# Row scores as four row tiles of 154 columns in four banks, with the keys split by parity

## The chip, the cores and the metric

The kernel runs on one core of a Trainium2 chip. The metric is the device time of one execution in microseconds. "Before" is the kernel without the change, "after" the kernel with it.

## The reference

The program is one transformer layer in float32 over `x` (4 batches of 1024 rows, 256 wide) and a context of 77 rows per batch:

```python
qh = (q @ Wq + bq).reshape(B, S, H, D_K).transpose(0, 2, 1, 3)   # q = layernorm(x), 16 heads of 16
kh = k @ Wk + bk                                                 # one key head for all heads
vh = v @ Wv + bv
scores = jnp.einsum('bhqd,bkd->bhqk', qh, kh) / jnp.sqrt(jnp.float32(D_K))
p = jax.nn.softmax(scores, axis=-1)
out = jnp.einsum('bhqk,bkd->bhqd', p, vh)
x = x + out.transpose(0, 2, 1, 3).reshape(B, S, H * D_K) @ Wo + bo
h = jax.nn.relu(layernorm(x) @ W1 + b1)                          # 1024 wide
x = x + h @ W2 + b2
```

## The kernel before

The 4096 rows are worked off in eight blocks of 512 (`NBLK`), a block in four parts of 128 rows (`NT`). Step `i` does the attention of block `i` and, from step 1 on (`ffn`), the feed-forward part of block `i - 1` between it; after step 7 the feed-forward part of block 7 follows alone. Every engine has its instructions written out in order by hand (`step` in each engine's function), and waits on semaphores. Most matmul operands are of the reduced float32 type (F32R), split in a high and a low part; `mm3` multiplies high by high, low by high and high by low.

The softmax needs the maximum of each row of scores before the exponentials. The maxima come from approximate scores of the high parts alone: `row_scores(u)` (L244), for unit `u = 4 * half + tile`; a half is 8 of the 16 heads, so a unit is 128 rows by 8 heads by 77 keys. The query block `qT[:, HI, hf, rows]` (128 features by 128 rows) is the stationary operand, `k_diag` the moving one. The 128 features are four groups of 32 (`PAIRS`), each holding an even and an odd head of 16 features (`PARS`). `k_diag[:, par]` has, for each of the four groups, the 77 keys' features where the group and the parity match and zeros elsewhere: 308 columns. So a unit is two full-array matmuls of 308 columns, one for each parity, into two of the four banks of `s_ps`; even units use banks 0 and 1, odd units banks 2 and 3. VectorE's `maximum(i, k)` (L593) reduces the 616 columns to 8 maxima.

In TensorE's `step` (L318) unit `k + 2` of the row scores follows hidden-layer group `k` (`ffn_in`, six matmuls of 512 columns), and waits for the maximum of unit `k`, which frees its banks. Units 0 and 1 belong to the step before: `scores_0(i + 1)` stands after the transposes of the second layer norm and ahead of the last output group `ffn_out(3)` (24 matmuls of 256 columns); it waits for the high part of the first query half (`q_hi`) and the diagonal keys (`kd_ready`). `scores_1(i + 1)` stands after `ffn_out(3)` and waits for the low parts of both halves (`q_lo`), because the second query half is computed in banks 2 and 3 (`query_bank`) and VectorE's `query_low` (L588) reads them there.

After unit 7 the maxima are transposed and the exact scores are computed keys by rows (`column_scores`, L259): four row tiles of 32 features side by side in the array, stationary `k_par[rows, a, par]` (77 columns), moving `qT[rows, b, hf]` (512 columns), into all four banks. `k_par` has the keys of all four groups with the other parity's features zero. ScalarE takes the exponential of the four banks at once (L467), and `values` (L277) multiplies them with the values in four column tiles.

GpSimd makes `k_diag` (`keys_diagonal`, L730, after unit 7's scores) and `k_par` (`keys_by_parity`, L739, after the last column scores) for the next step, besides `hidden_low` (L754, the low part of the hidden layer) and sums with a bias (`plus_row`). SyncE's queue loads the next block of x once `plus_row` has read the current one, and stores results.

Step 0 has no feed-forward work: there `row_scores` units follow one another on TensorE with nothing between but their waits, and `keep_warm` (L382) issues matmuls whose results nobody reads.

Of the kernel before, what the change touches and what calls it, by code (L numbers as in the profile page):

```python
# [5 lines left out]
F32R = mybir.dt.float32r  # L6
ALU = mybir.AluOpType
# [3 lines left out]
P = 128  # L11
NB, SEQ, D = 4, 1024, 256
KEYS = 77
# [5 lines left out]
BLK_PER_B = SEQ // BLK  # L19
# [3 lines left out]
HALVES = HEADS // HH  # L23
ROW = 32
PAIRS = P // ROW
PARS = 2
ROUNDS = HALVES * PARS
MROW = PAIRS * KEYS
UNITS = HALVES * NT
SCALE = float(DH) ** -0.5  # L30
EPS = 1e-5
HI, LO = 0, 1
# [6 lines left out]
def xattn_ffn(nc, x, ctx, Wq, bq, Wk, bk, Wv, bv, Wo, bo, W1, b1, W2, b2, out):  # L39
# [4 lines left out]
    def sb(name, shape, dt=F32):  # L44
        return stack.enter_context(nc.sbuf_tensor(name, shape, dt))

    def sem(name):
        return stack.enter_context(nc.semaphore(name))
# [5 lines left out]
    with stack:  # L54
# [16 lines left out]
        p_mask = sb("p_mask", [P, PAIRS, PARS])  # L71
        par_mask = sb("par_mask", [P, PARS])

        k_diag = sb("k_diag", [P, PARS, PAIRS, KEYS], F32R)
        k_par = sb("k_par", [P, 2, PARS, KEYS], F32R)

        minus_row = sb("minus_row", [P, ROUNDS], F32)
# [72 lines left out]
        xb_done, x2b_done = sem("xb_done"), sem("x2b_done")  # L150
        xnT_ps, xnT_hi, xnT_lo = sem("xnT_ps"), sem("xnT_hi"), sem("xnT_lo")
        q_ps, q_hi, q_lo = sem("q_ps"), sem("q_hi"), sem("q_lo")
        kd_ready, kp_ready, v_ready = sem("kd_ready"), sem("kp_ready"), sem("v_ready")
        score_ps, max_done = sem("score_ps"), sem("max_done")
        maxT_ps, maxT_done = sem("maxT_ps"), sem("maxT_done")
        st_ps, e_done, pv_ps = sem("st_ps"), sem("e_done"), sem("pv_ps")
# [64 lines left out]
        def _(eng):  # L221
# [21 lines left out]

            def row_scores(u):  # L244
                hf, t = divmod(u, NT)
                for par in range(PARS):
                    last = nc.tensor.matmul(s_ps[:, 2 * (u % 2) + par, 0:MROW],  # L247
                                            qT[:, HI, hf, t * P:(t + 1) * P],
                                            k_diag[:, par, :, :].rearrange("p h k -> p (h k)"),
                                            start=True, stop=True)  # L250
                last.then_inc(score_ps, 1)

# [6 lines left out]
            def column_scores(i, r):  # L259
                hf, par = half_parity(r)  # L260
                if r == 0:
                    eng.wait_ge(maxT_done, i + 1)
                    eng.wait_ge(kp_ready, i + 1)
                else:
                    eng.wait_ge(e_done, 4 * i + r)
                for n, (a, b) in enumerate(PASSES):
                    for j in range(PAIRS):
                        rows = slice(j * ROW, (j + 1) * ROW)
                        nc.tensor.matmul(s_ps[0:KEYS, j, :], k_par[rows, a, par, :], qT[rows, b, hf, :],  # L269
                                         start=(n == 0), stop=False)  # L270
                for j in range(PAIRS):
                    rows = slice(j * ROW, (j + 1) * ROW)
                    last = nc.tensor.matmul(s_ps[0:KEYS, j, :], pick_max[rows, r, :], maxT[rows, :],  # L273
                                            start=False, stop=True)
                last.then_inc(st_ps, 1)
# [42 lines left out]
            def step(i, ffn, more, ffn_before=True):  # L318
                if ffn and not ffn_before:
                    eng.wait_ge(w_lo_pool, 1 + len(pieces))  # L320
                for k in range(UNITS):
                    if ffn:
                        ffn_in(i - 1, k, ffn_before)
                    if k + 2 < UNITS:
                        eng.wait_ge(max_done, 8 * i + k + 1)
                        row_scores(k + 2)
                    if k == UNITS - 2:
                        transpose_maxima(i)
                column_scores(i, 0)
                if ffn:  # L330
                    ffn_out(0, waits=8 * (i - 1))
                column_scores(i, 1)
                values(i, 0)
                column_scores(i, 2)
                values(i, 1)
                column_scores(i, 3)
                values(i, 2)
                values(i, 3)
                if more:
                    transpose_rows(s_ps, xn, xn_done, xnT_ps, i + 1)  # L340
                if ffn:
                    ffn_out(1)
                elif more:
                    keep_warm(WARM_ROWS)
                if more:
                    eng.wait_ge(xnT_lo, 2 * (i + 2))
                    query(0)
                    if not ffn:
                        query(1)
                if not ffn:  # L350
                    eng.wait_ge(w_lo_pool, 1)
                eng.wait_ge(att_lo, 2 * (i + 1))
                for tp in range(2):
                    for t in (2 * tp, 2 * tp + 1):
                        last = mm3(t_ps[:, tp, (t % 2) * D:(t % 2 + 1) * D],
                                   lambda a, c: attT[:, a, c, t * P:(t + 1) * P],
                                   lambda b, c: wo[:, b, c, :], range(KC))
                    last.then_inc(o_ps, 1)
                if ffn and more:
                    query(1)  # L360
                if ffn:
                    ffn_out(2)
                else:
                    keep_warm(WARM_ROWS2)
                transpose_rows(t_ps, xn2, xn2_done, x2nT_ps, i)
                if more:
                    scores_0(i + 1)
                if ffn:
                    ffn_out(3)
                if more:  # L370
                    scores_1(i + 1)

            def scores_0(i):
                eng.wait_ge(q_hi, HALVES * i + 1)
                eng.wait_ge(kd_ready, i + 1)
                row_scores(0)

            def scores_1(i):
                eng.wait_ge(q_lo, HALVES * (i + 1))
                row_scores(1)  # L380

            def keep_warm(n, ps=g_ps):  # L382
# [172 lines left out]
        def _(eng):  # L555
# [37 lines left out]
            def maximum(i, k):  # L593
                hf, t = divmod(k, NT)
                eng.wait_ge(score_ps, 8 * i + k + 1)
                scores = s_ps[:, 2 * (k % 2):2 * (k % 2) + 2, 0:MROW].rearrange("p q (j k) -> p q j k", k=KEYS)
                rows = smax[:, t, :].rearrange("p (j s) -> p s j", s=ROW)[:, PARS * hf:PARS * hf + PARS, :]
                nc.vector.tensor_reduce(rows, scores, AX.X, ALU.max).then_inc(max_done, 1)  # L598

            def numerators(i, hf):  # L600
# [124 lines left out]
        def _(eng):  # L725
# [1 line left out]
                return nc.gpsimd.tensor_tensor(dst[:, :, :], src[:, :, :],  # L727
                                               row[:, :].unsqueeze(1).broadcast_to([P, NT, D]), ALU.add)

            def keys_diagonal(i):  # L730
                b = i // BLK_PER_B
                for par in range(PARS):
                    last = nc.gpsimd.tensor_tensor(
                        k_diag[:, par, :, :],
                        k_rep[:, HI, bass.ds(b * KEYS, KEYS)].unsqueeze(1).broadcast_to([P, PAIRS, KEYS]),
                        p_mask[:, :, par:par + 1].broadcast_to([P, PAIRS, KEYS]), ALU.mult)
                last.then_inc(kd_ready, 1)

            def keys_by_parity(i):  # L739
                b = i // BLK_PER_B  # L740
                for a in (HI, LO):
                    last = nc.gpsimd.tensor_tensor(
                        k_par[:, a, :, :],
                        k_rep[:, a, bass.ds(b * KEYS, KEYS)].unsqueeze(1).broadcast_to([P, PARS, KEYS]),
                        par_mask[:, :].unsqueeze(2).broadcast_to([P, PARS, KEYS]), ALU.mult)
                last.then_inc(kp_ready, 1)
# [21 lines left out]
            def step(i, ffn, more, stored):  # L768
                if ffn:
                    for k in range(UNITS):  # L770
                        hidden_low(i - 1, k)
                    if stored:
                        eng.wait_ge(out_stored, 32 * (i - 1))
                    x2_plus_bias(i - 1)
                if more:
                    eng.wait_ge(score_ps, 8 * (i + 1))
                    keys_diagonal(i + 1)
                    if not ffn:
                        for k in range(len(pieces)):
                            weight_low(k)  # L780
                    eng.wait_ge(st_ps, 4 * (i + 1))
                    keys_by_parity(i + 1)
                    eng.wait_ge(pv_ps, 4 * (i + 1))
                    values(i + 1)
                    eng.wait_ge(x2_done, 2 * (i + 1))
                    eng.wait_ge(xn_done, 4 * (i + 2))
                    plus_row(xb, x_sb, bo_bc).then_inc(xb_done, 1)
# [15 lines left out]
                                    base=DH - 1, pattern=[[DH, HH]], channel_multiplier=-1).then_inc(setup_pool, 1)  # L803
            eng.wait_ge(setup_pool, 7)
            eng.wait_ge(setup_dve, 2)
            keys_diagonal(0)
            eng.wait_ge(bias_loaded, 32)
            eng.wait_ge(x_half_loaded, 16)
            eng.wait_ge(x_loaded, 16)
            plus_row(xb, x_sb, bo_bc).then_inc(xb_done, 1)  # L810
            eng.wait_ge(masks_made, 2)
            keys_by_parity(0)
            eng.wait_ge(v_made, 1)
            values(0)
            eng.wait_ge(w_hi, 2)
# [34 lines left out]
```

## Time and profile before

| | us |
|---|---|
| median of 3 runs | 423.16 |
| lowest, highest | 422.83, 424.36 |
| profiled execution, its own time | 424.81 |
| its span in the trace | 423.1 |

| engine | busy us | share of the span |
|---|---|---|
| TensorE matmuls (PE) | 369.2 | 87% |
| TensorE weight loads (PEld) | 278.6 | 66% |
| VectorE (DVE) | 260.9 | 62% |
| ScalarE (ACT) | 235.6 | 56% |
| GpSimd (POOL) | 143.8 | 34% |

Weight loads can overlap matmuls. The ends of matmuls in the trace are modelled, their starts are not. The mean granted clock of TensorE is 0.96 of full speed. A step lasts 48.1 us from step 1 on (the copy of the transposed maxima starts at 74.46, 122.56, 170.72, 218.82, 266.91, 315.07 and 363.17). In the rows further on, times count from the start of the span; "L247" is line 247 of the kernel.

### The profile page before, as it was taken

How to read it: one execution, taken by the hardware profiler on the slowest of the kernel's cores; microseconds unless marked ns; L12 is line 12 of the kernel's file. 1: busy time of each engine (PE TensorE's matmuls, PEld its weight loads, DVE VectorE, ACT ScalarE, POOL GpSimd, SP SyncE). 2: the span in 40 equal slices, each digit the busy share in tenths (PEclk: the TensorE clock that was granted, in tenths of full speed). 3: DMA queues.
4: the chain of work that ended last, by engine and by line, in shares of the span. 5: the costliest groups of instructions: out<-in, count | busy, mean ns of one | idle time of the engine just before them, and what ended most of it. 6: DMA issues, size and time to landing. Idle time of an engine off the chain costs nothing.

```text
span 423.1 us, 6410 instructions
## 1 busy us (share of the span) xinstructions
PE 369.2 (87%) x2600; PEld 278.6 (66%) x2600; DVE 260.9 (62%) x531; ACT 235.6 (56%) x341; POOL 143.8 (34%) x139
## 2 busy tenths in 40 slices
PE   8769879868997899978997899989998799976897
PEld 7522768547882788547873688648774588636787
DVE  5765686468746786558746786558755685036451
ACT  3558317872487427782387526782377625781370
POOL 1592027612283026712274025712175024700110
PEclk9955699999999999999999999989999999998999
DMA  5900010001100010000200020000200000000001
GB/s 130 278 0 2 0 50 2 0 2 60 42 0 2 14 62 26 0 2 28 74 0 2 2 74 25 2 2 26 76 0 2 0 26 26 2 2 25 26 2 50
DMA packets 13316, 12.04 MB, mean 28 GB/s; under 512 B 2739, under 2 KB 13031, under 8 KB 13287
## 3 DMA queue, kind: packets, MB, share of 16 engines
q1 hardware_dynamic: 12743, 11.60, 8.8%
q8 instruction: 20, 0.33, 0.3%
q10 hardware_dynamic: 544, 0.03, 0.1%
q14 instruction: 9, 0.07, 0.1%
HBM read 7.44 MB, written 4.19 MB: 27 GB/s over the span
## 4 chain that ended last, share of the span: by engine, by line
PE 57%; ACT 20%; DVE 18%; issue 4%; DMA 1%; SPq 0%; DVEq 0%
PE g_ps L227 32%; ACT e_sb L467 11%; PE s_ps L227 7%; PE s_ps L269 6%; PE s_ps L247 4%; PE t_ps L235 3%; DVE st L558 3%; DVE x L661 2%; ACT logs L472 2%; DVE nmean L565 2%; ACT num_even L476 2%; PE s_ps L273 2%; ACT qT L449 1%; DVE attT L621 1%; DVE xnT L585 1%
## 5 line engine op out<-in xcount | busy, mean ns | idle before, releaser
L756 POOL TENSOR_TENSOR hT<-h_f,hT 128x512 fp32r<-128x512 f32 x56 | 72.8, 1299 | 84.4 <-ACT h_f L458 84.4
L227 PE MATMUL g_ps<-x2nT,w 128*128 128x512 f32 x384 | 100.1, 398 | 0.8 <-DVE x2nT L585 0.8
L227 PE MATMUL g_ps<-w,hT 128*128 128x256 f32 x672 | 85.7, 284 | 0.0
L227 PEld LDWEIGHTS g_ps<-w,hT 128*128 128x128 f32 x672 | 82.3, 190 | 4.2 <-POOL hT L756 2.9
L227 PEld LDWEIGHTS g_ps<-x2nT,w 128*128 128x128 f32 x384 | 68.7, 188 | 14.5 <-ACT h_f L458 1.7
L467 ACT ACTIVATE e_sb<-s_ps 77x2048 f32<-77x2048 f32 x32 | 60.0, 1874 | 22.7 <-PE s_ps L273 22.6
L454 ACT ACTIVATE hT<-g_ps,b_sb 128x512 fp32r<-128x512 f32 x64 | 44.0, 688 | 47.9 <-PE g_ps L227 46.8
L598 DVE TENSOR_REDUCE smax<-s_ps 128x8 f32<-128x616 f32 x64 | 50.5, 798 | 26.9 <-PE s_ps L247 26.9
L269 PE MATMUL s_ps<-qT,k_par 32*77 32x512 f32 x384 | 32.2, 439 | 16.7 <-ACT e_sb L467 15.7
L727 POOL TENSOR_TENSOR xb<-x_sb,bo_bc 128x1024 f32<-128x1024 f32 x8 | 19.2, 2395 | 76.6 <-DVE x L661 76.6
L289 PE MATMUL t_ps<-e_sb,v_cur 77*32 77x512 f32 x256 | 37.6, 662 | 7.0 <-ACT e_sb L467 6.9
L458 ACT ACTIVATE h_f<-g_ps,b_sb 128x512 f32<-128x512 f32 x64 | 43.5, 680 | 0.0
L269 PEld LDWEIGHTS s_ps<-qT,k_par 32*77 32x77 f32 x384 | 12.7, 151 | 40.9 <-ACT e_sb L467 33.0
L227 PE MATMUL s_ps<-xnT,wq 128*128 128x512 f32 x96 | 27.2, 425 | 8.5 <-DVE xnT L585 8.5
L438 ACT ACTIVATE lnv<-mv,eps_sb 128x4 f32<-128x4 f32 x16 | 4.7, 291 | 51.8 <-DVE nmean L565 51.8
L569 DVE TENSOR_TENSOR y<-rstd 128x4 f32<-128x4 f32 x16 | 11.5, 717 | 35.6 <-ACT rstd L440 35.6
L608 DVE TENSOR_TENSOR log_sum<-logs 128x512 f32<-128x512 f32 x16 | 11.1, 692 | 33.8 <-ACT logs L472 33.8
L247 PE MATMUL s_ps<-k_diag,qT 128*128 128x308 f32 x128 | 29.3, 313 | 2.2 <-DVE smax L598 1.1
L227 PE MATMUL t_ps<-wo,attT 128*128 128x256 f32 x192 | 26.2, 295 | 5.1 <-DVE attT L621 5.1
L727 POOL TENSOR_TENSOR x2b<-x,b_bc 128x1024 f32<-128x1024 f32 x8 | 19.6, 2448 | 31.5 <-DMA out_dram<-x2b 31.5
L227 PEld LDWEIGHTS t_ps<-wo,attT 128*128 128x128 f32 x192 | 24.8, 200 | 8.0 <-DVE attT L621 8.0
L247 PEld LDWEIGHTS s_ps<-k_diag,qT 128*128 128x128 f32 x128 | 22.4, 188 | 7.6 <-DVE smax L598 2.1
(84 smaller groups left out, 470.0 us busy)
## 6 DMA issues: line engine op xcount, KB each, us to landing
x_sb<-in_x_dram SPq DMA_DIRECT2D x7, 512.0 KB, 3.5
out_dram<-x2b SPq DMA_DIRECT2D x14, 256.0 KB, 2.1
w_raw<-in_L_ffn_W_dram SPq DMA_DIRECT2D x2, 1024.0 KB, 8.4
x_sb<-in_x_dram SPq DMA_DIRECT2D x2, 256.0 KB, 3.2
out_dram<-x2b SPq DMA_DIRECT2D x4, 128.0 KB, 1.7
ctx_sb<-in_ctx_dram SPq DMA_DIRECT2D x1, 308.0 KB
wq_raw<-in_L_xattn_Wq_dram SPq DMA_DIRECT2D x1, 256.0 KB, 4.5
wo_raw<-in_L_xattn_Wo_dram SPq DMA_DIRECT2D x1, 256.0 KB, 5.0
```

The source lines that it names most:

```text
L227: last = nc.tensor.matmul(o, lhs(a, s), rhs(b, s), start=(j == 0), stop=(j == n - 1))
L235: tr = nc.tensor.transpose(ps[:, c, t * P:(t + 1) * P], src[:, t, c * P:(c + 1) * P], ident[:, :])
L247: last = nc.tensor.matmul(s_ps[:, 2 * (u % 2) + par, 0:MROW], qT[:, HI, hf, t * P:(t + 1) * P], k_diag[:, par, :, :].rearrange("p h k -> p ...
L269: nc.tensor.matmul(s_ps[0:KEYS, j, :], k_par[rows, a, par, :], qT[rows, b, hf, :], start=(n == 0), stop=False)
L289: last = nc.tensor.matmul(t_ps[j * ROW:(j + 1) * ROW, par, :], v_cur[:, par, :, :].rearrange("k a d -> k (a d)"), e_sb[:, r, j, :], start= ...
L454: nc.scalar.activation(hT[:, HI, k, :], g_ps[:, k % 2, :], ACT.Relu, bias=b1_sb[:, k:k + 1]).then_inc(h_hi, 1)
L458: nc.scalar.activation(h_f[:, k % 2, :], g_ps[:, k % 2, :], ACT.Relu, bias=b1_sb[:, k:k + 1]).then_inc(hf_done, 1)
L467: nc.scalar.activation(e_sb[:, r, :, :], s_ps[0:KEYS, :, :], ACT.Exp, scale=SCALE).then_inc(e_done, 1)
L558: nc.vector.bn_stats(st[n][:, t, :], src[:, t, :]).then_inc(stats_done[n], 1)
L598: nc.vector.tensor_reduce(rows, scores, AX.X, ALU.max).then_inc(max_done, 1)
L727: return nc.gpsimd.tensor_tensor(dst[:, :, :], src[:, :, :], row[:, :].unsqueeze(1).broadcast_to([P, NT, D]), ALU.add)
L756: nc.gpsimd.tensor_tensor(hT[:, LO, k, :], h_f[:, k % 2, :], f(hT[:, HI, k, :]), ALU.subtract).then_inc(h_lo, 1)
```

## The change

`row_scores` becomes four matmuls, one for each group of 32 features, each in its own row tile of the array and its own bank. The stationary operand is the group's 32 features by 128 rows, the moving operand `k_par` of the group: 77 keys with the even head's features and 77 with the odd head's, 154 columns. `MROW` changes from 308 to 154. A unit fills all four banks, so a unit waits for the maximum of the unit before it. The maximum reads 4 banks of 154 columns. `scores_0` waits for the low parts of both query halves and for `kp_ready`, `scores_1` for the maximum of unit 0. `k_diag`, `keys_diagonal` and `kd_ready` are gone, and with them GpSimd's wait for the row scores (`score_ps`).

```diff
-MROW = PAIRS * KEYS
+MROW = PARS * KEYS
...
             def row_scores(u):
                 hf, t = divmod(u, NT)
-                for par in range(PARS):
-                    last = nc.tensor.matmul(s_ps[:, 2 * (u % 2) + par, 0:MROW],
-                                            qT[:, HI, hf, t * P:(t + 1) * P],
-                                            k_diag[:, par, :, :].rearrange("p h k -> p (h k)"),
+                for j in range(PAIRS):
+                    rows = slice(j * ROW, (j + 1) * ROW)
+                    last = nc.tensor.matmul(s_ps[:, j, 0:MROW], qT[rows, HI, hf, t * P:(t + 1) * P],
+                                            k_par[rows, HI, :, :].rearrange("p q k -> p (q k)"),
                                             start=True, stop=True)
                 last.then_inc(score_ps, 1)
...
                 if r == 0:
                     eng.wait_ge(maxT_done, i + 1)
-                    eng.wait_ge(kp_ready, i + 1)
...
                     if k + 2 < UNITS:
-                        eng.wait_ge(max_done, 8 * i + k + 1)
+                        eng.wait_ge(max_done, 8 * i + k + 2)
                         row_scores(k + 2)
...
             def scores_0(i):
-                eng.wait_ge(q_hi, HALVES * i + 1)
-                eng.wait_ge(kd_ready, i + 1)
+                eng.wait_ge(q_lo, HALVES * (i + 1))
+                eng.wait_ge(kp_ready, i + 1)
                 row_scores(0)
 
             def scores_1(i):
-                eng.wait_ge(q_lo, HALVES * (i + 1))
+                eng.wait_ge(max_done, 8 * i + 1)
                 row_scores(1)
...
                 eng.wait_ge(score_ps, 8 * i + k + 1)
-                scores = s_ps[:, 2 * (k % 2):2 * (k % 2) + 2, 0:MROW].rearrange("p q (j k) -> p q j k", k=KEYS)
-                rows = smax[:, t, :].rearrange("p (j s) -> p s j", s=ROW)[:, PARS * hf:PARS * hf + PARS, :]
+                scores = s_ps[:, :, 0:MROW].rearrange("p j (q k) -> p j q k", k=KEYS)
+                rows = smax[:, t, :].rearrange("p (j s) -> p j s", s=ROW)[:, :, PARS * hf:PARS * hf + PARS]
                 nc.vector.tensor_reduce(rows, scores, AX.X, ALU.max).then_inc(max_done, 1)
...
                 if more:
-                    eng.wait_ge(score_ps, 8 * (i + 1))
-                    keys_diagonal(i + 1)
...
             eng.wait_ge(setup_pool, 7)
             eng.wait_ge(setup_dve, 2)
-            keys_diagonal(0)
+            eng.wait_ge(masks_made, 2)
+            keys_by_parity(0)
             eng.wait_ge(bias_loaded, 32)
             eng.wait_ge(x_half_loaded, 16)
             eng.wait_ge(x_loaded, 16)
             plus_row(xb, x_sb, bo_bc).then_inc(xb_done, 1)
-            eng.wait_ge(masks_made, 2)
-            keys_by_parity(0)
```

## Rows read from the trace of the kernel before

**Rows 1.** The page: busy time by engine, and the chain that ended last.

```profile
PE 369.2 (87%) x2600; PEld 278.6 (66%) x2600; DVE 260.9 (62%) x531; ACT 235.6 (56%) x341; POOL 143.8 (34%) x139
...
PE 57%; ACT 20%; DVE 18%; issue 4%; DMA 1%; SPq 0%; DVEq 0%
```

**Rows 2.** The chain of waits in order of time, step 4: start us, us, what.

```profile
207.54 0.28 PE s_ps L247 x2
207.82 1.40 PE g_ps L227 x6
```

**Rows 3.** Timeline of one unit: start us, us, engine line op out<-in xcount [idle before <-releaser].

```profile
208.92 1.30 POOL L756 TENSOR_TENSOR hT<-h_f,hT 128x512 fp32r<-128x512 f32 x1 [9.46 <-ACT h_f L458]
209.54 0.80 DVE L598 TENSOR_REDUCE smax<-s_ps 128x8 f32<-128x616 f32 x1 [0.55 <-PE s_ps L247]
...
210.27 0.63 PE L227 MATMUL g_ps<-x2nT,w 128*128 128x512 f32 x2
210.51 0.42 PEld L247 LDWEIGHTS s_ps<-k_diag,qT 128*128 128x128 f32 x2
211.02 0.39 PE L227 MATMUL g_ps<-x2nT,w 128*128 128x512 f32 x1
```

**Rows 4.** Groups by form, the diagonal keys: busy us, mean ns | idle before.

```profile
L733 POOL TENSOR_TENSOR k_diag<-k_rep,p_mask 128x308 fp32r<-128x308 f32 x16 | 10.9, 702 | 9.5 <-DVE k_rep L691 5.9 <-PE s_ps L247 3.6
```

**Rows 5.** Timeline from full array to row tiles, with the exponential waited for.

```profile
220.68 1.88 ACT L467 ACTIVATE e_sb<-s_ps 77x2048 f32<-77x2048 f32 x1
...
223.37 0.28 PE L227 MATMUL g_ps<-w,hT 128*128 128x256 f32 x1
223.57 0.15 PEld L269 LDWEIGHTS s_ps<-qT,k_par 32*77 32x77 f32 x4
```

**Rows 6.** Timeline of two rounds of row tiles, and from row tiles to full array.

```profile
219.99 0.40 PE L269 MATMUL s_ps<-qT,k_par 32*77 32x512 f32 x4
220.22 0.41 PE L273 MATMUL s_ps<-maxT,pick_max 32*77 32x512 f32 x4
...
220.55 0.19 PEld L227 LDWEIGHTS g_ps<-w,hT 128*128 128x128 f32 x1 [0.40 <-POOL hT L756]
```

**Rows 7.** Timeline of step 0's row scores, TensorE and VectorE.

```profile
15.90 0.55 PE L247 MATMUL s_ps<-k_diag,qT 128*128 128x308 f32 x2 [1.01 <-DVE qT L590]
16.29 1.28 PE L384 MATMUL t_ps<-ident 128*128 128x128 f32 x10
17.89 4.39 DVE L598 TENSOR_REDUCE smax<-s_ps 128x8 f32<-128x616 f32 x6 [0.60 <-PE s_ps L247]
19.45 0.30 PEld L247 LDWEIGHTS s_ps<-k_diag,qT 128*128 128x128 f32 x2 [0.41 <-DVE smax L598]
19.45 0.41 PE L247 MATMUL s_ps<-k_diag,qT 128*128 128x308 f32 x1 [0.15 <-DVE smax L598]
```

**Rows 8.** Timeline of the end of step 3, unit 0 of step 4.

```profile
202.18 0.74 DVE L590 SCALAR_TENSOR_TENSOR qT<-s_ps,bq_sb,qT 128x512 fp32r<-128x512 f32 x1
202.48 0.19 PEld L247 LDWEIGHTS s_ps<-k_diag,qT 128*128 128x128 f32 x1
202.88 0.28 PE L227 MATMUL g_ps<-w,hT 128*128 128x256 f32 x1
...
204.52 0.79 DVE L598 TENSOR_REDUCE smax<-s_ps 128x8 f32<-128x616 f32 x1
```

**Rows 9.** Timeline of the start of step 1.

```profile
61.53 1.22 PEld L227 LDWEIGHTS g_ps<-x2nT,w 128*128 128x128 f32 x6 [1.05 <-issue]
...
61.93 1.50 DVE L598 TENSOR_REDUCE smax<-s_ps 128x8 f32<-128x616 f32 x2
```

**Rows 10.** Stretches: from:to, length, busy us of each engine, PEclk, DMA share, GB/s.

```profile
26.00:48.00 22.00, 18.32 (x97) 7.54 (x98) 13.79 (x22) 15.03 (x18) 7.88 (x10) 0.50 0.00 1
...
254.00:302.00 48.00, 43.81 (x313) 33.84 (x312) 31.86 (x64) 28.33 (x41) 17.66 (x16) 0.96 0.07 23
```

**Rows 11.** Timeline of two-pass matmuls in column tiles.

```profile
227.80 1.06 PE L289 MATMUL t_ps<-e_sb,v_cur 77*32 77x512 f32 x8
```

More of the change, by code:

```diff
@@ L72, in xattn_ffn @@
         par_mask = sb("par_mask", [P, PARS])
-        k_diag = sb("k_diag", [P, PARS, PAIRS, KEYS], F32R)
         k_par = sb("k_par", [P, 2, PARS, KEYS], F32R)
@@ L152, in xattn_ffn @@
         q_ps, q_hi, q_lo = sem("q_ps"), sem("q_hi"), sem("q_lo")
-        kd_ready, kp_ready, v_ready = sem("kd_ready"), sem("kp_ready"), sem("v_ready")
+        kp_ready, v_ready = sem("kp_ready"), sem("v_ready")
         score_ps, max_done = sem("score_ps"), sem("max_done")
@@ L728, in plus_row @@
                                                row[:, :].unsqueeze(1).broadcast_to([P, NT, D]), ALU.add)
[L730 to L737, printed above, removed]
             def keys_by_parity(i):
```

## The prediction

> **What bounds the kernel now.** I read the page first (shares of busy time, the chain of waits by engine), then the chain in order of time over the end of one step and the start of the next, then the timeline of the same stretch engine by engine, and last single crossings between TensorE's full-array and row-tile work. The page shows TensorE busy for 87% of the span and carrying 57% of the chain [rows 1]. In the chain of step 4, the stretch in which the row scores stand is TensorE without a gap: 0.28 us of row scores, 1.40 us of a hidden-layer group (six matmuls of 512 columns), again and again [rows 2]. Beside it, within one such unit of 1.68 us, VectorE's maximum takes 0.80 us and GpSimd's subtraction 1.30 [rows 3]; ScalarE has two passes of about 0.7 there. All of them fit. So in steps 1 to 7 a row score's price is TensorE time on the path, one for one. Step 0 has no hidden-layer work between the scores, and there six maxima follow one another on VectorE in 4.39 us (0.73 each) with TensorE ahead of them [rows 7]: that only works because a unit uses two banks and the next unit the other two.
>
> **The change part by part.**
>
> *Removed: the block-diagonal keys.* GpSimd loses sixteen operations of 702 ns, 10.9 us [rows 4]. GpSimd is idle for most of the span, and nothing waited for these last: nothing gained on the path. In step 0 the weights' low parts may start some us earlier, off the path too. `keys_by_parity(0)` takes the place of `keys_diagonal(0)` ahead of `plus_row`; it now needs the masks as well, which VectorE makes before both low parts of the first queries, and these are what the scores at 15.90 wait for [rows 7]: nothing, and if the masks were late an estimated 0.5 us once, left to the range. The load of the next block of x, behind `plus_row` and SyncE's wait for it, goes a little later and has all of step 0. In later steps GpSimd writes the parity keys right after the last column scores, ahead of the whole output projection, so that their new reader finds them; the wait on them costs nothing. VectorE's maximum reads the same 616 elements and writes the same 8: I keep 0.80.
>
> *Row scores inside the unit: two full-array matmuls of 308 columns become four row tiles of 154.* Streaming alone would fall: a round of four row tiles of 512 columns takes 0.23 us (219.99 to 220.22, [rows 6]), the four run side by side, so 154 columns take 0.07. But the trace shows what surrounds such a round. Going from full array to row tiles, the last full matmul of 256 columns starts at 223.37 and the tiles' first weight load only at 223.57 [rows 5], though the exponential that it waits for had ended at 222.56; 256 columns stream in 0.11, so 0.09 to 0.10 is spent emptying the array, and the weights are not loaded ahead. Going back, the last round of 512 columns starts at 220.22 to 220.24 and the next full weight load at 220.55, 0.32 later, 0.11 more than its 0.21 of streaming [rows 6]. Inside full-array work the load is ahead: in today's unit the row scores' load starts at 210.51, with the last hidden-layer matmul, and the next hidden-layer matmul at 211.02 [rows 3]: 0.51 from matmul to matmul. The new path between the same two points: 0.32 (512 columns and emptying), 0.11 to load 128 weight columns uncovered (two loads take 0.30 [rows 7] at 0.19 each [rows 8], so they follow at 0.11; the four tiles' loads run together, as the four of 0.15 within one 0.15 do [rows 5]), 0.17 (0.07 of streaming, 0.10 of emptying), 0.11 for the next full load. That is 0.71 against 0.51: +0.195 per unit. Six units in each of seven steps: 42 x 0.195 = +8.2.
>
> The Trainium skill, "TensorEngine Tiling (Array Packing)", Key Properties, says that changing the tiling mode, not just the tile, drains TensorE. The trace agrees at both crossings, with the 0.09 to 0.11 us above. Without the drain the sum would be that of the faster rival below.
>
> The bounds of this term: if loads and emptying were hidden as in full-array work, 0.07 in place of 0.28, -0.21 per unit; if the four loads of 128 columns ran one after the other, 3 x 0.11 more, +0.52.
>
> *The new wait in the unit.* `row_scores(k+2)` waits for maximum k+1, not k. Queued behind it on TensorE are the rest of the step's matmuls. A recorded end trails the streaming by about 0.17 (a load and a matmul of 308 columns: 0.41 = 0.11 + 0.13 + 0.17 [rows 7]). So the maximum starts some 0.28 after the scores' matmuls start and ends by 1.1; the next score's load stands about 1.7 after their start. It is 0.6 us early: nothing.
>
> *Row scores 0 and 1 of the next step.* Score 0 now waits for the low part of query half 1. Today its load starts at 202.48, under the transposes, and the output group behind it starts at 202.88; the low part is computed 202.18 to 202.92 [rows 8]. New: load at 202.96, scores' end of emptying at 203.24, load of the next, matmul at 203.35. That is +0.47, with the output group, score 1 and the whole hidden layer queued behind. Score 1 waits for maximum 0, which ends at 205.31 [rows 8], before the output group ends even unshifted; its crossings cost +0.20. Six such places (into steps 2 to 7): 6 x 0.67 = +4.0.
>
> *Into step 1* there is no output group between. Score 1 then waits for a maximum that VectorE does only after the low rows: it starts at 61.93 [rows 9], ends 62.7; score 1 loads at 62.75, and the first hidden-layer group's load, today at 61.53 [rows 9], goes at 63.03: +1.5. With room behind those tiles this would be hidden, but the group is next in TensorE's queue.
>
> *Step 0's eight units* lose their double buffer: each is load and matmul 0.35 (today 0.41 for 308 columns from load to recorded end [rows 7], less 0.06), 0.04, maximum 0.79, 0.04 = 1.22 in place of 0.73. Placed one by one: maximum 0 at 16.3 to 17.1, maximum 1 to 18.3, then ten warming matmuls (1.28 [rows 7]), maximum 2 to 19.8, five more by 25.9, and about 0.3 because the clock falls to its half level on the way. The last maximum ends at 26.2, today at 22.3 (17.89 + 4.39), and the transposes behind it run slower: +4.2.
>
> *Clock.* Step 0's attention runs at 0.50 granted (1.2 GHz of 2.4) [rows 10]. The whole low stretch slides by 4; whether it gets longer or shorter is open, -0.5 to +1.5, centre 0. The step of 254 to 302 has a mean of 0.96 [rows 10] and is no longer than its neighbours; other phases may cost 1.5 each. Centre 0.
>
> Sum: 8.2 + 4.0 + 1.5 + 4.2 = +17.9. The profiled execution took 424.81 with a span of 423.1, so 442.7 and 441.0; it lies 1.65 above the median of the three runs. On the median of 423.16: **441.1**.
>
> **Rivals.**
> 1. *The array is not emptied, and weights are loaded ahead* (faster). For: streaming falls by three quarters, and row tiles among themselves are loaded ahead (rounds at 0.23). Against: both crossings [rows 5, 6]. It would give 42 x -0.21 = -8.8, +0.1 at each of six step ends (the later wait less one gain), +1.3 and +3.6 in step 0: -3.3, 419.9. It decides where the tiles' load starts less than 0.23 after the last full matmul of 512 columns starts. The Trainium skill, "TensorE: Matmul & The Clock Gate", Part 3, The mechanism, has TensorE pull a weight load ahead of matmuls in flight when it goes to another row group or to the background weights; that rule would bring this case. The trace shows it within row tiles and within full work, not between them.
> 2. *Narrow single-pass matmuls stream slower.* No matmul of this reduced type in the trace has fewer than 256 columns. The bound from above is the two-pass type: eight of 512 columns as four column tiles side by side in 1.06 [rows 11], about 0.43 a pass, 4 times the single-pass rate. 154 columns would take 0.26, +0.19 on each of 64 scores: +12 more, 453.
> 3. *The four loads run in series*: +0.33 on 64, some +20 more, 461. Against: [rows 5].
> 4. *The clock falls more often*, because scores now use little of the array and its pauses grow: three to six more windows at half speed of 3 us, some on the path: +4 to +8, 447.
> 5. *It does nothing to the time*: the crossings would have to cost just what streaming saves (0.21), and step 0's serial units fit elsewhere. Against: step 0 alone.
>
> **How the numbers follow.** Forecast 0.70 (own range 438 to 445), rival 1 0.05, rival 2 0.12, rival 3 0.03, rival 4 0.08, rival 5 0.02. The time is the forecast's. The range 436 to 454 holds forecast, 4, most of 2 and leaves out 1, 3 and 5. About 0.5% is what can be told from no change. Slower by more than 0.5% is everything but 1 and 5: 0.93; faster is 1: 0.05; same is 5: 0.02.
>
> **What would show it.** In the profile after: gaps of TensorE on both sides of each L247-group (in the chain, a unit of 1.87 to 1.88 in place of 1.68); the tiles' load 0.32 after the last matmul of 512; the output group 0.47 later after the transposes, released by VectorE's query low part; maxima of step 0 at 1.2 pitch, released by TensorE; step period 49.9 in place of 48.1. Wrong if a unit is at or under 1.68 (rival 1), if the tiles' rounds exceed 0.1 (rival 2), or if loads of one score start 0.1 apart (rival 3).

## The result and the profile after

| | before | after |
|---|---|---|
| median us | 423.07 (4 runs, 422.83 to 424.36) | 445.98 (4 runs, 445.51 to 447.14) |
| profiled execution, own time | 424.81 | 445.51 |
| span | 423.1 | 443.8 |
| mean granted clock of TensorE, as a share of 2.4 GHz | 0.96 | 0.954 |

The changed kernel is slower: ratio 1.0517, 95% interval 1.0479 to 1.0556, 22.9 us. The forecast was 441.1 (+18), the range 436 to 454. The medians differ by 2 us more than the two profiled executions (20.7 us), because before's profiled execution (424.81) was slower than all four of its timed runs, and after's equals the fastest of its four. What follows accounts for the 20.7.

The page of after, busy time and chain, to be read against [rows 1]:

```profile
PE 377.5 (85%) x2728; PEld 272.4 (61%) x2728; DVE 251.9 (57%) x531; ACT 235.3 (53%) x341; POOL 133.0 (30%) x123
...
PE 56%; DVE 20%; ACT 19%; issue 4%; DMA 1%; SPq 0%; DVEq 0%
```

TensorE's busy time rose by 8 us although its row scores stream a quarter of the columns side by side. The chain in order of time, step 4, to be read against [rows 2]:

```profile
222.95 1.57 PE g_ps L226 x6
224.53 0.27 PE s_ps L247 x3
224.80 1.60 PE g_ps L226 x6
226.40 0.27 PE s_ps L247 x3
```

The scores still show as 0.27 us, about as before, but the hidden-layer group beside them grew from 1.40 to 1.57 or 1.60. The price of the row tiles stands in their neighbour's row, since the chain books what lies between two matmuls to one of them. What counts is the whole unit, scores and hidden-layer group together: two take 3.71, so one takes 1.855 in place of 1.68. The timeline of one crossing (start us, us, engine, line), to be read against [rows 3]:

```profile
224.14 0.39 PE L226 MATMUL g_ps<-x2nT,w 128*128 128x512 f32 x1
224.46 0.19 PEld L247 LDWEIGHTS s_ps<-k_par,qT 32*128 32x128 f32 x4 [0.36 <-issue]
224.46 0.34 PE L247 MATMUL s_ps<-k_par,qT 32*128 32x154 f32 x4
224.73 0.30 PEld L226 LDWEIGHTS g_ps<-x2nT,w 128*128 128x128 f32 x2
224.73 0.50 PE L226 MATMUL g_ps<-x2nT,w 128*128 128x512 f32 x1
224.85 0.80 DVE L596 TENSOR_REDUCE smax<-s_ps 128x8 f32<-128x616 f32 x1 [0.71 <-PE s_ps L247]
```

The last full matmul starts at 224.14, the tiles' load 0.32 later; the four loads fit in one 0.19. The next full load comes 0.27 after theirs, and its matmul is recorded with 0.50 where one whose load is covered (run beside the matmul before it) has 0.39. I read the 0.11 between them as the uncovered load. From matmul to matmul that is 0.32 + 0.27 + 0.11 = 0.70 against 0.51. The idle time is put down to "issue": no semaphore explains it.

The end of a step, to be read against [rows 8]:

```profile
216.64 0.74 DVE L588 SCALAR_TENSOR_TENSOR qT<-s_ps,bq_sb,qT 128x512 fp32r<-128x512 f32 x1
216.78 0.44 PE L234 MATMUL t_ps<-ident,xn 128*128 128x128 f32 x2
217.44 0.19 PEld L247 LDWEIGHTS s_ps<-k_par,qT 32*128 32x128 f32 x4 [0.46 <-DVE qT L588]
217.71 0.19 PEld L226 LDWEIGHTS g_ps<-w,hT 128*128 128x128 f32 x1
```

Row scores 0 start to load 0.06 after VectorE's low part ends (217.38). And step 0, to be read against [rows 7], in the chain of waits:

```profile
19.12 0.30 PE s_ps L247 x4
19.43 0.02 issue
19.45 0.81 DVE smax L596
20.26 0.04 issue
20.30 0.53 PE s_ps L247 x3
20.83 0.02 issue
20.86 0.81 DVE smax L596
```

Scores and maximum alternate. From 19.75 to 36.8 the clock is at half and a unit takes 1.41 (0.53 + 0.81 + two hand-overs); before, it took 0.73.

One number per step, the start of ScalarE's copy of the transposed maxima (`maxT`), cuts the whole span into stretches (us):

| stretch | before | after | difference |
|---|---|---|---|
| start to step 0's copy | 23.14 | 28.49 | +5.35 |
| to step 1's | 51.32 | 54.03 | +2.7 |
| to step 2's, step 3's | 48.10, 48.16 | 51.39, 51.35 | +3.3, +3.2 |
| to step 4's, 5's, 6's, 7's | 48.10, 48.09, 48.15, 48.11 | 49.78, 49.78, 49.75, 49.79 | +1.7 each |
| from step 7's to the end | 59.91 | 59.44 | -0.5 |

Steps 2 and 3 have 1.6 us that steps 4 to 7 lack. The stretches of eight us around three row scores 0 show why (from:to, length, busy us of PE, PEld, DVE, ACT, POOL, PEclk, DMA share, GB/s):

```profile
113.00:121.00 8.00, 7.61 (x45) 6.55 (x46) 5.01 (x10) 1.09 (x2) 0.00 (x0) 0.79 0.16 57
164.00:172.00 8.00, 7.29 (x43) 6.28 (x44) 4.99 (x10) 1.09 (x2) 0.00 (x0) 0.79 0.19 64
215.00:223.00 8.00, 6.97 (x51) 5.44 (x52) 6.04 (x13) 1.45 (x4) 0.00 (x0) 1.00 0.30 92
```

In the first two the clock is at its lower level for 3.4 us, from 0.5 and 0.4 us after the scores' load, in the third not. The output group behind takes 4.55 in the one and 3.02 in the other:

```profile
115.14 4.55 PE g_ps L226 x24
...
217.78 3.02 PE g_ps L226 x24
```

Not every low stretch costs time. A third of 3.4 us, from 200.7 to 204.1, lies in the stretch from step 3's copy to step 4's, over a group that then takes 3.79 in the chain:

```profile
202.05 3.79 PE g_ps L226 x24
```

That stretch is 49.78 all the same, as the three behind it.

### The profile page after: what moved, and what is told of

It is laid out like the page before. It is cut to its first block, busy times and chain, and to the rows that moved or that the text cites. A ratio compares the mean times of both kernels' runs of the same rounds, so it can differ in the third digit from the quotient of the medians.

```text
span 443.8 us, 6642 instructions
## 1 busy us (share of the span) xinstructions
PE 377.5 (85%) x2728; PEld 272.4 (61%) x2728; DVE 251.9 (57%) x531; ACT 235.3 (53%) x341; POOL 133.0 (30%) x123
## 4 chain that ended last, share of the span: by engine, by line
PE 56%; DVE 20%; ACT 19%; issue 4%; DMA 1%; SPq 0%; DVEq 0%
PE g_ps L226 34%; ACT e_sb L465 11%; PE s_ps L226 6%; PE s_ps L267 5%; PE s_ps L247 4%; DVE st L556 3%; ACT logs L470 2%; DVE x L659 2%; DVE nmean L563 2%; DVE xn L577 2%; ACT num_even L474 2%; PE s_ps L271 1%; DVE smax L596 1%; DVE qT L588 1%; ACT qT L447 1%
## 5 line engine op out<-in xcount | busy, mean ns | idle before, releaser
L226 PE MATMUL g_ps<-x2nT,w 128*128 128x512 f32 x384 | 106.5, 415 | 0.0
L226 PE MATMUL g_ps<-w,hT 128*128 128x256 f32 x672 | 88.8, 291 | 0.0
L226 PEld LDWEIGHTS g_ps<-w,hT 128*128 128x128 f32 x672 | 84.6, 198 | 4.7 <-POOL hT L745 2.9
L465 ACT ACTIVATE e_sb<-s_ps 77x2048 f32<-77x2048 f32 x32 | 60.0, 1874 | 21.0 <-PE s_ps L271 20.9
L267 PE MATMUL s_ps<-qT,k_par 32*77 32x512 f32 x384 | 30.8, 423 | 17.5 <-ACT e_sb L465 16.7
L287 PE MATMUL t_ps<-e_sb,v_cur 77*32 77x512 f32 x256 | 35.0, 619 | 7.9 <-ACT e_sb L465 7.9
L247 PE MATMUL s_ps<-k_par,qT 32*128 32x154 f32 x256 | 23.1, 351 | 10.9 <-DVE smax L596 7.8
L247 PEld LDWEIGHTS s_ps<-k_par,qT 32*128 32x128 f32 x256 | 13.0, 192 | 30.5 <-issue 15.6
```

What stands on the lines that cost most here:

```text
L226: last = nc.tensor.matmul(o, lhs(a, s), rhs(b, s), start=(j == 0), stop=(j == n - 1))
L247: last = nc.tensor.matmul(s_ps[:, j, 0:MROW], qT[rows, HI, hf, t * P:(t + 1) * P], k_par[rows, HI, :, :].rearrange("p q k -> p (q k)"), st ...
L287: last = nc.tensor.matmul(t_ps[j * ROW:(j + 1) * ROW, par, :], v_cur[:, par, :, :].rearrange("k a d -> k (a d)"), e_sb[:, r, j, :], start= ...
L465: nc.scalar.activation(e_sb[:, r, :, :], s_ps[0:KEYS, :, :], ACT.Exp, scale=SCALE).then_inc(e_done, 1)
```

## The experiments

Each kernel was timed beside before; before's own median there was 426.05 (for e1 to e4), 425.1 (e5 to e8) and 424.56 (e9, e10). Ratios are to that; "step" is the distance of two copies of the maxima in steps 2 to 7 of the profile.

| kernel | median us | ratio (95%) | step us |
|---|---|---|---|
| after | 445.98 | 1.0517 (1.0479 to 1.0556) | 49.78, two 51.4 |
| e1_wait0 | 429.52 | 1.0069 (1.0034 to 1.0105) | 48.56 to 48.65 |
| e2_serial | 434.12 | 1.0202 (1.0161 to 1.0243) | 48.15 to 48.28 |
| e3_allwaits | 439.01 | 1.032 (1.0277 to 1.0363) | 48.64 to 48.68 |
| e4_halves | 440.78 | 1.0366 (1.0329 to 1.0403) | 50.10 |
| e5_warm | 444.78 | 1.0468 (1.0403 to 1.0533) | 49.77 to 49.87 |
| e6_twice | 456.12 | 1.0714 (1.0661 to 1.0767) | 50.70, two 52.2 and 52.3 |
| e7_otherbank | 441.89 | 1.0391 (1.0337 to 1.0445) | 49.39 to 49.51 |
| e8_warm0 | 421.34 | 0.992 (0.9888 to 0.9952) | 48.07 to 48.17 |
| e9_nodiag | 424.76 | 0.9999 (0.9976 to 1.0022) | 48.06 to 48.17 |
| e10_both | 440.68 | 1.0376 (1.0336 to 1.0416) | 49.38 to 49.53 |

My theory after the result: the loss is three separate things, the emptying of the array at each crossing, the one later wait at a step's end, and the serial units of step 0. The main rival: it is the waits alone, and the row tiles cost nothing or gain.

**The waits without the row tiles.** e1_wait0 changes one line of before:

```diff
             def scores_0(i):
-                eng.wait_ge(q_hi, HALVES * i + 1)
+                eng.wait_ge(q_lo, HALVES * (i + 1))
```

> Before, with one wait of the change: scores_0 waits for the low parts of both query halves. My theory: TensorE's row scores load at 202.96 in place of 202.48 at each of six step ends, +0.45 each, about +2.7 us (425.8). Rival (the wait is absorbed, as the hidden layer waits for other things behind it): within 0.5 us of before.

Measured 1.0069, 2.9 us (1.4 to 4.5). A step went from 48.1 to 48.6, +0.5, six times (2.8 in all). The wait is not absorbed. It is the step that shows this; that the median comes so near the expected 2.7 is partly chance. e1's profiled execution is 5.1 above before's: 2.8 in these six steps, another 2.8 ahead of step 0's copy, 1.0 on the way to step 1's and -1.5 behind step 7's.

e2_serial takes the waits for the maxima alone:

```diff
-                        eng.wait_ge(max_done, 8 * i + k + 1)
+                        eng.wait_ge(max_done, 8 * i + k + 2)
...
                 eng.wait_ge(q_lo, HALVES * (i + 1))
+                eng.wait_ge(max_done, 8 * i + 1)
                 row_scores(1)
```

> Before, with the change's waits for the maxima (unit k+2 for maximum k+1, scores_1 for maximum 0), still two full-array matmuls in two banks. My theory: nothing in steps 1 to 7's units; in step 0 the units go from 0.73 to about 1.3 us each (the clock half for part of them), +4.5 to +5.5, and the entry into step 1 +1.3; together +6 to +7 (429.5). Rival (the steady units also wait): 42 units longer than 1.68, over +10.

Measured 1.0202, 8.6 us (6.9 to 10.4), above the expected +6 to +7 at the centre. The step is 48.15 to 48.28, 0.1 more than before: in the steady steps the double buffer is not needed. It is in step 0 and on the way into step 1. In e2's profile step 0's copy comes 5.7 later than in before, and the stretch to step 1's is 54.75 in place of 51.32, +3.4 where 1.3 was expected. The clock, at its lower level from 66.1 to 72.9 there (before was at the upper), is a likely reason for the rest; no run takes it apart. Step 0's units, once the clock is low, take 1.77 in the chain:

```profile
22.36 0.90 PE s_ps L247 x2
23.26 0.02 issue
23.28 0.81 DVE smax L599
24.09 0.04 issue
24.14 0.90 PE s_ps L247 x2
```

e3_allwaits has both edits.

> Before, with all the waits of the change and none of its row tiles. My theory: the sum of the two runs above, +9 to +10 (432.5), and so the rest of the measured +22.9, some 13, is the row tiles' own: 42 units at 0.175 (7.4), six step ends at 0.2 (1.2), and what the clock does. Rival (the row tiles cost nothing and the waits all): +20 and more here.

Measured 1.032, 13.6 us (11.8 to 15.5), some 4 more than expected. e1 and e2 together give 2.7%, e3 3.2% (2.8 to 3.6), and the intervals overlap. The profile of e3 has a reason for an excess that is none of the waits: its first scores start at 20.15, those of after, which wait for the same low parts, at 16.23. Ahead of them the context's load took 5.53 (4.64 in after), and twelve warming matmuls that the edit doesn't touch took 2.64 (1.38 in after):

```profile
1.81 5.53 DMA ctx_sb<-in_ctx_dram
...
8.67 2.64 PE g_ps L385 x12
```

Whether the other runs of e3 started as late isn't shown. The step is 48.66, that of e1 and e2 together. So in a steady step of 49.78 the waits are 0.55 of the 1.68, and the remaining 1.12 comes with the row tiles. In the whole kernel the waits account for about half: by the medians 3.2% of 5.2%, by the profiles 15.1 less the 3.9 of the later start, some 11 of 20.7 us.

**The crossing without the waits.** e4_halves keeps before's keys, banks and waits, and only splits a unit into two row tiles of 64 features instead of two full matmuls:

```diff
-                for par in range(PARS):
-                    last = nc.tensor.matmul(s_ps[:, 2 * (u % 2) + par, 0:MROW],
-                                            qT[:, HI, hf, t * P:(t + 1) * P],
-                                            k_diag[:, par, :, :].rearrange("p h k -> p (h k)"),
+                for j in range(2):
+                    rows = slice(j * 64, (j + 1) * 64)
+                    last = nc.tensor.matmul(s_ps[:, 2 * (u % 2) + j, 0:MROW],
+                                            qT[rows, HI, hf, t * P:(t + 1) * P],
+                                            k_diag[rows, :, 2 * j:2 * j + 2, :].rearrange("p q h k -> p q (h k)"),
...
```

(VectorE's maximum reads the same 616 scores in the new order.)

> Before, with its double buffer, its keys and its waits, but each unit as two row tiles of 64 features with 308 columns in place of two full-array matmuls of 308 columns. Streaming falls by 0.13 us a unit. My theory (every change between full array and row tiles empties the array and uncovers a weight load): 0.10 + 0.11 + 0.13 + 0.10 + 0.11 less 0.02 = 0.53 in place of 0.28, unit 1.92 to 1.93, 56 scores x 0.25 = +14 and 1 to 2 in step 0: +15 (438). Rival (the loss in the changed kernel is not from crossings but from its waits): faster than before, by up to 56 x 0.13 = 7 us.

Measured 1.0366, 15.6 us (14.0 to 17.2). Half the streaming, and 2.0 us more per step: 8 x 0.25, as expected. The chain:

```profile
216.42 0.34 PE s_ps L248 x2
216.76 1.60 PE g_ps L227 x6
```

A unit of 1.93 in place of 1.68. There is no new wait in this kernel, so the rival falls: going from full-array matmuls to row tiles and back costs by itself.

**What a row-tile round costs once there.** e6_twice issues after's four matmuls twice in each unit.

```diff
-                for j in range(PAIRS):
+                for n in range(2 * PAIRS):
+                    j = n % PAIRS
```

> After, with each unit's four row-tile matmuls issued twice (the second time over the first). My theory: a second round in the same mode costs only its weight loads, 0.11 (four together, ahead of it), against 0.175 for a unit's crossings: unit 1.96, 56 x 0.11 = +6, 1 to 1.5 in step 0: +7 to +8 (453.5). Rival A (154 columns stream at a quarter of the rate): a round 0.26, +15 and more. Rival B (four loads in series): a round 0.43, +24.

Measured 1.0714 against after's 1.0517, 2% or some 8 us more, where +7 to +8 was expected. In the chain, with twice the matmuls:

```profile
235.26 0.39 PE s_ps L248 x8
235.64 1.57 PE g_ps L226 x6
```

Unit 1.96, so the second round adds 0.11, the time of one load. That rules out loads in series (four of 0.11) and a quarter-rate stream of 154 columns (0.26). I read it as a round that is bound by its weight load once the array is in row tiles; the first round's remaining price is then the crossing. The two profiled executions lie 10.1 apart: 5.4 in the six stretches of steps 2 to 7 (0.9 each, 8 x 0.11), 2.1 ahead of step 0's copy, 2.1 on the way to step 1's and 0.5 behind step 7's. Two of its steps are 1.6 or 1.5 longer than the others by a low stretch of the clock, as in after, so these explain none of the difference.

**The later wait, from after's side.** e7_otherbank computes query half 1 in a bank that is free then, so that scores 0 need only the first half's low part:

```diff
-            return 2 + m
+            return g_ps[:, 0, :] if m == 1 and i >= 2 else s_ps[:, 2 + m, :]
...
+                    eng.wait_ge(out_done, 2 * (i - 1) + 1)
+                    query(1, i + 1)
...
+                    if ffn and k == 0:
+                        eng.wait_ge(q_lo, HALVES * (i + 1))
...
-                eng.wait_ge(q_lo, HALVES * (i + 1))
+                eng.wait_ge(q_lo, HALVES * (i + 1) - (1 if i >= 2 else 0))
```

> After, with the second query half of blocks 2 to 7 computed in the free bank 0 of g_ps in place of s_ps bank 3. scores_0 then waits for the first half's low part only; TensorE waits for the second's ahead of the next step's first hidden-layer group. My theory: row scores 0 load right after the transposes and their emptying (0.21 after the last one in place of 0.49): 6 x 0.3 to 0.45 = 2 to 2.7 us less than after (443.5), step period 49.4. Rival (the low part is waited for one place later all the same): as after.

Step 49.39 to 49.51, 0.3 less than after, at the lower end of what was expected. The ratio of 1.0391 is 1.3% below after's, some 5 us: 2 are the steps, and the profile has no low stretch at a step's end where after's had two, 3.2. The load now stands right behind the transposes, with no semaphore before it. It starts 1.34 after their first matmul (212.18), where in after it starts 1.63 after it (215.81 to 217.44):

```profile
212.82 0.76 PE L234 MATMUL t_ps<-ident,xn 128*128 128x128 f32 x4
213.52 0.35 PE L247 MATMUL s_ps<-k_par,qT 32*128 32x154 f32 x4
```

**The clock.** e5_warm puts a warming matmul where TensorE waits in after for these 0.3 us:

```diff
+                if i > 0:
+                    keep_warm(1, s_ps)
                 eng.wait_ge(q_lo, HALVES * (i + 1))
```

> After, with one warming matmul (two passes of 128 columns, 0.22 us) between the last transposes and scores_0's wait, from step 1's scores on; its output bank is free and the wait of 0.34 us covers it. My theory: in the changed kernel's profile the clock fell to half for 3.4 us right at scores_0 of steps 2 and 3 and cost 1.6 us each, because the new wait adds idle time behind the earlier 0.9 us; with the gap filled no window falls there, 1.5 to 3 us less than after (443.5 to 444.5). Rival (which windows fall is set by where they lie, idle 0.3 us or not): as after, within 1 us.

No step of its profile lost 1.6 us, but its median is 1.0468 (1.0403 to 1.0533), and the interval overlaps after's: not settled by the times. What the traces show: with the added wait and row tiles (after, e6) a low stretch began 0.41 to 0.53 us after scores 0's load at 4 of 12 step ends (steps 2 to 7); with the wait and full-array scores (e1, e3) at none of 12; without the added wait's idle time (e5, e7, e8, e10) at none of 24. That fits idle time and small tiles together as the cause, but the cases are too few to show it.

e8_warm0 puts warming matmuls into before's step 0:

```diff
-WARM_CTX, WARM_NORM, WARM_SCORES, WARM_ROWS, WARM_ROWS2 = 9, 6, 5, 2, 16
+WARM_CTX, WARM_NORM, WARM_SCORES, WARM_ROWS, WARM_ROWS2 = 9, 6, 5, 8, 16
+WARM_UNIT, WARM_EXP = 1, 6
...
                         row_scores(k + 2)
+                        if not ffn:
+                            keep_warm(WARM_UNIT)
...
+                else:
+                    keep_warm(WARM_EXP)
```

> Before, with more warming matmuls in step 0: one after each of row scores 2 to 7, six after the first column scores, 8 in place of 2 ahead of the queries. My theory: the granted clock stays at 2.4 GHz where it is at 1.2 for 27 us in step 0; the column scores then take 1.2 in place of 2.0 us, the two query groups 3 in place of 5: 4 to 6 us less than before. Rival (step 0 is bound by ScalarE and VectorE, and the warming matmuls only lengthen TensorE's queue): within 1 us of before or slower.

A little faster than before, and clear of it: 0.992 (0.9888 to 0.9952), 3.4 us by the medians. The stretch of [rows 10] in it:

```profile
26.00:48.00 22.00, 16.00 (x140) 9.21 (x141) 15.09 (x28) 16.25 (x21) 10.51 (x12) 0.95 0.00 1
```

0.95 in place of 0.50, and step 0 is 3.7 us shorter (47.62 between the first two copies in place of 51.32). It gained less than 4 to 6. The clock still fell once, over the queries (4.62 in the chain, about before's 4.94). And its profiled execution, at 423.62 the slowest of its runs, is only 1.2 faster than before's: step 0's copy comes 2.5 later (25.61 against 23.14), because the context's load (5.41 against 4.37) and the first warming matmuls (2.38 against 1.38) took longer, neither of which the edit touches.

**The removed keys.** e9_nodiag makes GpSimd's diagonal keys once, for block 0, and never again; it leaves out those of the other batches.

```diff
-                eng.wait_ge(kd_ready, i + 1)
+                eng.wait_ge(kd_ready, 1)
...
-                    eng.wait_ge(score_ps, 8 * (i + 1))
-                    keys_diagonal(i + 1)
```

> Before, with GpSimd's block-diagonal keys made once for block 0 and never again (left out: the diagonal keys of the other batches). My theory, as in the prediction: they lie beside everything, within 0.5 us of before; VectorE's small operations for the next layer norm get shorter where GpSimd is now idle, and nobody waits for them. Rival (they delay something on the path): 1 us or more faster.

0.9999 (0.9976 to 1.0022): nothing, as forecast. VectorE's small operations got their time back and nobody needed it (the first row is e9's, the second before's, at the same place):

```profile
224.47 0.16 DVE L571 SCALAR_TENSOR_TENSOR vy<-mv,y 128x4 f32<-128x4 f32 x1
...
224.56 0.62 DVE L571 SCALAR_TENSOR_TENSOR vy<-mv,y 128x4 f32<-128x4 f32 x1
```

**Both mends on after.** e10_both joins e7's and e8's edits.

> After, with the second query half in the free bank and with the additional warming matmuls of step 0. My theory: what each of the two gave alone adds up, 3 to 4 us and 3.5 to 4.5 us less than after, about 438, with a step period of 49.45; still slower than before, as the crossings stay. Rival (step 0's serial units leave no room for the warming matmuls, or hold the clock anyway): as with the other bank alone.

1.0376 (1.0336 to 1.0416) against e7's 1.0391: in time the warming matmuls gave nothing that can be told, as the rival had it. In this kernel they stand between row-tile rounds, and the clock fell at 19.1 all the same and stayed at its lower level for 13.7 us:

```profile
19.10:32.80 13.70, 11.93 (x65) 7.63 (x64) 6.66 (x15) 3.49 (x6) 8.33 (x7) 0.50 0.04 15
```

They did shorten the low stretch, which lasts 30.7 us in e7's profile (19.7 to 50.4). From step 0's copy to step 1's that brought only 0.9 us (53.05 against 53.94): twelve of the warming matmuls (2.08) now stand in the chain themselves, and the clock fell again at 49.8, over the queries (4.62 in the chain, 3.08 in e7).

## Why the prediction was right, and where it was off

*The unit, +0.195 for 42 units: right in mechanism, 10% too large.* Measured 1.855 less 1.68 = +0.175, 7.4 us in place of 8.2. The emptying and the two uncovered loads are at the places named, with 0.32 and 0.11 as read from [rows 5, 6]. The way back was 0.16 from the scores' first column to the next load (0.27 less the load of 0.11), forecast 0.17, from matmul to matmul the crossing adds 0.19; the other 0.015 lies in the spacing of the group's other five matmuls, where I can't assign it. The Trainium skill, "TensorEngine Tiling (Array Packing)", Key Properties, has it that a change of tiling mode drains TensorE. The traces agree: 0.32 from the last matmul of 512 columns to the tiles' load in after, and in e4, with tiles of 64 rows, 0.25 more a unit with half the streaming.

*The wait inside the unit: nothing. Right.* In e2 the steady step moved by 0.1.

*Row scores 0 and 1, +0.67 at six step ends: right, measured 0.63.* e1 gives 0.5 for the wait with its uncovered load, forecast 0.47. The remaining 1.68 - 0.5 - 6 x 0.175 leaves 0.13 for scores 1 and the crossings, forecast 0.20.

*Into step 1, +1.5.* From the start of VectorE's low rows to the first hidden-layer load it took 0.81 before (60.72 to 61.53) and 2.48 after:

```profile
64.09 1.29 DVE L583 TENSOR_TENSOR x2nT<-t_ps,x2nT 128x512 fp32r<-128x512 f32 x2 [1.05 <-ACT x2nT L443]
...
66.14 0.29 PEld L247 LDWEIGHTS s_ps<-k_par,qT 32*128 32x128 f32 x4 [2.48 <-DVE smax L596]
...
66.57 0.50 PEld L226 LDWEIGHTS g_ps<-x2nT,w 128*128 128x128 f32 x2
```

+1.67: the wait is the one named. The 0.17 over it fits the half clock there, from 64.1 to 70.9 (the tiles' load took 0.29 in place of 0.19). That the stretch's sum, +2.7, equals 1.5 + 6 x 0.195 is partly chance: after had the upper level from 36.8 to 50.5, where before had none, and lost it again at 50.5 and 64.1.

*Step 0's serial units, +4.2: undersized.* Measured +5.35 from the start, 0.3 of it a later first score (16.2 against 15.9 for the score after the low parts; the context's load took 4.64 against 4.37). The step that failed is the 0.3 for the clock: I let it fall at about the same time as before, at most for the last two units. It fell at 19.75 in place of 22.77, five units ran at 0.53 from load to end in place of 0.35, and the transposes behind took 1.13 in place of 0.77: 1.3 together, where the forecast had 0.6. Of these the units took 0.9 in place of 0.3, the transposes 0.36 in place of 0.3.

*The clock, centre 0: the other miss.* Two stretches of 3.4 us at the lower level fell on output groups and cost 1.6 each, +3.2. The tail gained 0.5, and not by the clock: both kernels have one low stretch of 3.4 us there, over the same group (4.61 in before's chain, 4.52 in after's). 0.3 of the gain lies in the last 96 matmuls (10.93 against 11.21), and its cause stays open. The prediction priced one such at 1.5 and let gains and losses balance. Rival 4 (more half-clock stretches, 447) was thus in part true beside the forecast, and the measured 446 lies between the two.

*Sum:* 7.4 + 6 x 0.63 + 1.7 + 5.35 + 3.2 - 0.5 = 20.9 for the 20.7 between the profiled executions, with what the clock did inside step 0 left as one balance near zero.

*Rival 1* (faster, weights loaded ahead) is excluded by after and e4. The Trainium skill, "TensorE: Matmul & The Clock Gate", Part 3, The mechanism, has a weight load pulled ahead when it goes to another row group. Inside row-tile work the trace agrees (e6: 0.11 for a whole second round). At a crossing it does not: the load starts 0.32 after a matmul of 512 columns does, 0.11 more than its 0.21 of streaming. *Rivals 2 and 3* are excluded by e6, *rival 5* by the result.

## What to carry to other kernels

Count the changes of tiling on TensorE, not the columns: a group of row tiles between full-array matmuls cost 0.47 us here in place of 0.28, whatever its 0.07 of streaming, so here it would pay only if it saved more streaming than the 0.4 us of emptying and uncovered loads, or stood where TensorE changes anyway. Before filling all banks with one unit, look for the stretches with no other work between the units: over the eight units of step 0 the double buffer was worth 5.7 us (e2), and something on the way into step 1; in the steady steps 0.1. And look at the clock where a wait is added: in after two of six step ends with the added wait cost 1.6 us more than the rest, though no run settles that the wait was the reason. Warming matmuls in the one step that ran at the lower level gave 3.4 us on the kernel before, and nothing that can be told on the changed one.

## What the runs showed of the hardware that I had not expected

In e10 TensorE is recorded busy for 11.93 of 13.7 us, with row-tile scores and two-pass warming matmuls, and the granted clock stays at 1.2 GHz throughout. In e8 the same warming matmuls between full-array scores kept 2.4 GHz from before the scores to 45.7 us. So a TensorE that the profile shows as busy can still be at its lower level. Which of the two differences counts, the serial waits or the tiles' small share of the array, was not taken apart. Without warming matmuls between the scores, the clock fell at 22.8 in before, at 23.1 in e4 (tiles of 64 rows, double buffer kept), at 21.7 in e2 (serial, full array) and at 19.7 in after (both). In e3, serial and full array too, it fell at 27.3, with scores that began 3.9 later than after's. So in these traces neither alone brought the early fall.
